# Splitting the layer-0 feed-forward weights into half-precision pairs during the first attention

### Which function is being tuned?

```
x = x + tanh(g_xattn[0]) * L0_xattn(layernorm(x), ctx)
x = x + tanh(g_ffn[0])   * L0_ffn(layernorm(x))     # 16 experts, 4 picked per row, hidden 176
...
def L0_ffn(x):
    combine = top4(softmax(x @ gate_w.T)), normalised
    shared = (silu(x @ sg.T) * (x @ su.T)) @ shared_down.T * sigmoid(x @ shared_gate_vec.T)
    sparse = sum over experts e of (silu(x @ g[e].T) * (x @ u[e].T)) @ down[e].T * combine[:, e]
    return shared + sparse
x = x + tanh(g_xattn[1]) * L1_xattn(...); x = x + tanh(g_ffn[1]) * L1_ffn(...)
```

### Which lines change?

Splitting in units during the attention.

The weights are cut into 16 units of 1507 columns (1216 for one expert, 291 of the shared weights and the gate). For each unit, the sync engine loads it into one buffer in SBUF; each of the 8 group steps of a batch splits an eighth (188 or 189 columns): ScalarE writes the high halves, GpSimd scales by 64 and subtracts; the pair is then stored to HBM as float16, and the next unit is loaded. After the attention the shared pairs are loaded with two transfers and the experts' pairs with sixteen. The splits in normalise and in sparse_ffn and their staging buffers are gone. The ring of projection-weight buffers goes from 3 to 2.

```diff
-        RING = 3
+        RING = 2
...
+        unit = m.sb("unit", [P, HALF_W + EXTRA_W], F32)
+        pair16 = m.sb("pair16", [P, 2, HALF_W + EXTRA_W], F16)
...
+            def load_unit(u):
+                reach(sp, unit_low, G * u)
+                for into, src in units["loads"](unit, u):
+                    sp.dma_start(into, src).then_inc(unit_part, 16)
+                    parts[0] += 16
+
+            def store_unit(u):
+                sp.wait_ge(unit_low, G * (u + 1))
+                for into, src in units["stores"](pair16, u):
+                    sp.dma_start(into, src).then_inc(unit_stored, 16)
+
+            sp.wait_ge(zeros_ready, 1)
+            load_unit(0)
             for q in range(G):
                 reach(sp, wo_low, q - RING + 1)
                 sp.dma_start(wo_stage[q % RING]...).then_inc(wo_loaded[q % RING], 16)
-            sp.wait_ge(zeros_ready, 1)
-            prepare(sp, zeros)
+                if q == RING - 1:
+                    sp.wait_ge(unit_part, parts[0])
+                    sp.sem_inc(unit_ready, 1)
+            units["clear"](sp, zeros)
+            for u in range(B):
+                store_unit(u)
+                if u + 1 < B:
+                    load_unit(u + 1)
+                    sp.wait_ge(unit_part, parts[0])
+                    sp.sem_inc(unit_ready, 1)
+            sp.wait_ge(unit_stored, 32 * B)
+            units["finish"](sp)
...
# GpSimd, at the end of each step (norm_p_last, then scales, come before it)
+                if live(0):
+                    unit_rest(b, g)
+            def unit_rest(b, g):
+                n = n_of(b, g)
+                w, pair = unit[:, slices[g]], pair16[:, :, slices[g]]
+                pool.wait_ge(unit_high, n + 1)
+                nc.gpsimd.tensor_tensor(w, w, r["ws"][:].broadcast_to(w.shape), ALU.mult).then_inc(unit_scaled, 1)
+                pool.wait_ge(unit_scaled, n + 1)
+                nc.gpsimd.tensor_tensor(pair[:, 1, :], w, pair[:, 0, :], ALU.subtract).then_inc(unit_low, 1)
...
# ScalarE, at the end of each step
+                if live(0):
+                    if g == 0:
+                        act.wait_ge(unit_ready, b + 1)
+                        reach(act, unit_stored, b * 32)
+                    nc.scalar.activation(pair16[:, 0, slices[g]], unit[:, slices[g]], ACT.Copy,
+                                         scale=WS).then_inc(unit_high, 1)
...
# sparse_ffn: sync engine, and what TensorE waits for ahead of the experts
-            sp.wait_ge(s["cleared"], 2)
             for e in range(E):
-                reach(sp, s["w_low"], e - 1)
-                sp.dma_start(stage[e % 2][:, 0:DOWN + D], by_expert[:, e, 0:DOWN + D])...
-                sp.dma_start(stage[e % 2][0:HIDDEN - P, DOWN + D:HALF], ...)...
+                sp.dma_start(weights[:, e * EW:(e + 1) * EW], by_expert[:, e, :]).then_inc(s["w_loaded"], 16)
...
-            pe.wait_ge(s["w_low"], E)
+            pe.wait_ge(s["w_loaded"], 16 * E)
...
-                if 5 <= n < 5 + E:
-                    split_high(n - 5)
...
-                if 6 <= n < 6 + E:
-                    split_low(n - 6)
...
# normalise ahead of the feed-forward: no chunks to split, the shared pairs are loaded
+            def load_shared(sp):
+                for i in range(2):
+                    sp.dma_start(flat[i][:], shared16[:, i, 0:SHARED_W]).then_inc(shared_loaded, 16)
+                sp.wait_ge(shared_loaded, 32)
+
+            normalise(nc, r, "f0_n", None, (), load_shared, keep=...)
```

More of the change, by code:

```diff
@@ L34 @@
 EXPERT_W = 2 * (2 * KT * HIDDEN + 2 * D)
+HALF_W = EXPERT_W // 2
+SHARED_W = SHARED_TILES0 * TILE_W
+EXTRA_W = -(-(SHARED_W + KT * (E0 + 1)) // B)
 def blocks_at_most(experts, picks):
@@ L153, in split_weights, with attention0 @@
         return m.sems
-def attention0(nc, r, out_weights, prepare):
+def attention0(nc, r, out_weights, units):
     SCALE = float(DH) ** -0.5
@@ L200, in attention0 @@
         zeros_ready = m.sem("zeros_ready")
+        unit = m.sb("unit", [P, HALF_W + EXTRA_W], F32)
+        pair16 = m.sb("pair16", [P, 2, HALF_W + EXTRA_W], F16)
+        slices = [slice((HALF_W + EXTRA_W) * i // G, (HALF_W + EXTRA_W) * (i + 1) // G) for i in range(G)]
+        unit_part, unit_ready, unit_stored = m.sem("unit_part"), m.sem("unit_ready"), m.sem("unit_stored")
+        unit_high, unit_scaled, unit_low = m.sem("unit_high"), m.sem("unit_scaled"), m.sem("unit_low")
         bq = m.ps("bq", [P, 4, DH], F32)
@@ L259, in _ @@
         def _(sp):
+            parts = [0]
+            def load_unit(u):
[9 more added lines that the diff above has]
+            load_unit(0)
             for q in range(G):
@@ L605, in step @@
                                             ALU.subtract).then_inc(wo_low, 1)
+                if live(0):
[7 more added lines that the diff above has]
+                nc.gpsimd.tensor_tensor(pair[:, 1, :], w, pair[:, 0, :], ALU.subtract).then_inc(unit_low, 1)
+            nc.gpsimd.memset(unit[:], 0.0)
             nc.gpsimd.memset(zeros[:], 0.0).then_inc(zeros_ready, 1)
@@ L975, in sparse_ffn @@
         low = m.sb(f"{tag}_low", [P, 2, 512], F16)
-        stage = [m.sb(f"{tag}_wstage{i}", [P, HALF], F32) for i in range(2)]
         xblk = m.sb(f"{tag}_xblk", [P, FETCH, D], F32)
@@ L1011, in sparse_ffn @@
         bh = [br[:, 0, :], m.ps(f"{tag}_bh", [P, 2 * P], F32)[:]]
-        names = ("g", "u", "silu", "hidden", "whole", "rest", "downed", "added", "w_high", "w_low",
+        names = ("g", "u", "silu", "hidden", "whole", "rest", "downed", "added",
                  "shifted_r", "ex_r", "step", "mask_r", "ranked", "rows_r", "owner_r", "scattered",
-                 "cleared", "x_turned", "xh_r", "xl_r", "gu_r", "act_r", "h_r", "h_turned", "hh_r", "hl_r", "y_r", "y_taken", "combined")
+                 "w_loaded", "x_turned", "xh_r", "xl_r", "gu_r", "act_r", "h_r", "h_turned", "hh_r", "hl_r", "y_r", "y_taken", "combined")
         s = {n: m.sem(f"{tag}_{n}") for n in names}
-        w_loaded = [m.sem(f"{tag}_wloaded{i}") for i in range(2)]
         x_loaded = [m.sem(f"{tag}_xloaded{i}") for i in range(FETCH)]
@@ L1029, in _ @@
             sp.wait_ge(r["prepared"], r["prepared_all"])
-            sp.wait_ge(s["cleared"], 2)
             for e in range(E):
-                reach(sp, s["w_low"], e - 1)
-                sp.dma_start(stage[e % 2][:, 0:DOWN + D], by_expert[:, e, 0:DOWN + D]).then_inc(w_loaded[e % 2], 16)
-                sp.dma_start(stage[e % 2][0:HIDDEN - P, DOWN + D:HALF],
-                             by_expert[0:HIDDEN - P, e, DOWN + D:HALF]).then_inc(w_loaded[e % 2], 16)
+                sp.dma_start(weights[:, e * EW:(e + 1) * EW], by_expert[:, e, :]).then_inc(s["w_loaded"], 16)
             sp.wait_ge(s["scattered"], 16 * B * K)
@@ L1145, in _ @@
         def _(act):
[L1146 to L1149, removed]
             for n in range(STEPS + 1):
@@ L1292, in add_shared @@
                 done.then_inc(s["added"], 1)
[L1294 to L1299, removed]
             shift()
@@ L1366, in _ @@
         def _(pool):
-            for i in range(2):
-                nc.gpsimd.memset(stage[i][:, DOWN + D:HALF], 0.0).then_inc(s["cleared"], 1)
             pool.wait_ge(s["rows_r"], 1)
@@ L1854, in program @@
         by_row = nc.dram_tensor("by_row", (NBLK0 * P, D), F32, kind="Internal").ap()
-        by_expert = nc.dram_tensor("by_expert", (P, E0, EXPERT_W // 2), F32, kind="Internal").ap()
+        by_expert = nc.dram_tensor("by_expert", (P, E0, EXPERT_W), F16, kind="Internal").ap()
+        shared16 = nc.dram_tensor("shared16", (P, 2, B * EXTRA_W), F16, kind="Internal").ap()
+        gw0 = [m.sb(f"gw0_{i}", [P, KT, E0 + 1], F16) for i in range(2)]
         r["prepared"] = m.sem("prepared")
         r["prepared_all"] = 0
-        def prepare(sp, zeros):
+        tiles = t["f0_w"].rearrange("p (j c) -> p j c", c=TILE_W)
@@ new lines, in unit_loads @@
+        def unit_loads(unit, u):
+            gate_up = unit[:, 0:2 * KT * HIDDEN].rearrange("p (k w c) -> p w k c", w=2, k=KT)
+            at = 0
+            while at < HIDDEN:
+                j, c = divmod(u * HIDDEN + at, P)
+                n = min(P - c, HIDDEN - at)
+                for w in range(2):
+                    yield (gate_up[:, w, :, at:at + n],
+                           tiles[:, j, 0:2 * D].rearrange("p (w k c) -> p w k c", w=2, k=KT)[:, w, :, c:c + n])
+                at += n
+            at = 0
+            while at < HIDDEN:
+                j, c = divmod(u * HIDDEN + at, P)
+                half, i = divmod(at, P)
+                n = min(P - c, HIDDEN - at, P - i)
+                first = 2 * KT * HIDDEN + half * D
+                yield unit[i:i + n, first:first + D], tiles[c:c + n, j, 2 * D:]
+                at += n
+            first, to = u * EXTRA_W, min((u + 1) * EXTRA_W, SHARED_W)
+            if first < to:
+                yield unit[:, HALF_W:HALF_W + to - first], t["f0_w"][:, ROUTED0 * TILE_W + first:ROUTED0 * TILE_W + to]
```

(26 more changed lines are left out.)

### What does the profiler show before the change?

How to read it: one execution, slowest core, us unless ns; L and a number is a source line. 1 busy time by engine, 2 the same in 40 slices (tenths; PEclk the granted TensorE clock), 3 DMA queues, 4 the chain that set the end, 5 groups by cost and what they waited for, 6 DMA issues and landing times. The chain is left out here.

```text
span 1833.4 us, 39615 instructions
## 1 busy us (share of the span) xinstructions
PE 1507.3 (82%) x11666; PEld 1164.7 (64%) x11666; DVE 1258.1 (69%) x4545; ACT 1045.0 (57%) x3220; POOL 774.5 (42%) x1204
## 2 busy tenths in 40 slices
PE   0599999999999999994852899950189999599998
PEld 0488888888888888883521577740156666355554
DVE  5599999999999999995731555544445655544444
ACT  4588888888888888883420455530047777122222
POOL 0766666666666666662175000027446553000000
PEclk9999999999999999997876999985579999599999
DMA  7664000000000000001152243333210100000000
GB/s 277 203 188 109 10 0 0 0 0 0 0 0 0 0 0 0 0 2 53 48 166 100 86 123 123 123 96 105 89 36 22 28 21 7 3 1 12 12 11 11
DMA packets 73446, 94.64 MB, mean 52 GB/s; under 512 B 22778, under 2 KB 61050, under 8 KB 71830
## 3 DMA queue, kind: packets, MB, share of 16 engines
q1 hardware_dynamic: 67222, 76.85, 13.5%
q0 software_dynamic: 6144, 16.79, 2.8%
HBM read 62.41 MB, written 39.85 MB: 56 GB/s over the span
## 5 line engine op out<-in xcount | busy, mean ns | idle before, releaser
L666 ACT ACTIVATE prob<-bS,ntop 128x128 f32<-128x128 f32 x512 | 181.1, 369 | 50.1 <-DVE ntop L477 50.1
L574 POOL TENSOR_TENSOR rs<-ve,half 128x6 f32<-128x6 f32 x128 | 177.5, 1387 | 0.0
L1380 POOL DMA_INDIRECT f_xn<-by_row,f_rows x64 | 60.5, 946 | 246.9 <-DMA by_row<-f_yst 227.7
L450 DVE TENSOR_SCALAR qn<-qn,mv,rs 128x128 f32<-128x128 f32 x512 | 144.4, 344 | 6.3 <-POOL rs L574 4.7
L321 PE MATMUL bS<-kT,qT 128*128 128x128 f32 x1024 | 137.1, 277 | 13.0 <-ACT prob L666 12.8
L582 POOL TENSOR_SCALAR kv<-kv,rs,nb 128x128 f32<-128x128 f32 x256 | 132.3, 522 | 27.5 <-POOL nb L577 27.5
L297 PE MATMUL bq<-w,xq 128*128 128x256 f16 x1024 | 133.6, 274 | 7.0 <-DVE xq L422 7.0
L637 ACT ACTIVATE qT<-bqT,vecs 128x256 f32<-128x256 f32 x256 | 134.7, 594 | 3.3 <-PE bqT L281 3.3
L321 PEld LDWEIGHTS bS<-kT,qT 128*128 128x128 f32 x1024 | 125.0, 192 | 16.6 <-issue 14.1
L338 PE MATMUL bO<-pT,kv 128*128 128x256 f32 x512 | 131.9, 380 | 1.9 <-ACT pT L650 1.9
L355 PE MATMUL bY<-wproj,catq 128*128 128x256 f16 x1024 | 132.7, 273 | 0.8 <-DVE catq L497 0.8
(11 more groups left out here) (287 smaller groups left out, 4213.7 us busy)
## 6 DMA issues: line engine op xcount, KB each, us to landing
by_slot<-zeros SPq DMA_DIRECT2D x1, 10112.0 KB, 32.8
f_xblk<-by_slot SPq DMA_DIRECT2D x79, 128.0 KB, 2.2
by_row<-f_yst SPq DMA_DIRECT2D x79, 128.0 KB, 1.7
f_wstage<-by_expert SPq DMA_DIRECT2D x16, 480.0 KB
l_piece<-in_f_w SPq DMA_DIRECT2D x16, 312.0 KB, 2.9
wo_stage<-in_wproj SPq DMA_DIRECT2D x8, 512.0 KB, 4.3
by_expert<-in_f_w SPq DMA_DIRECT2D x18, 128.0 KB, 2.8
x<-in_x SPq DMA_DIRECT2D x1, 2048.0 KB, 8.2
```

The costliest lines, as they stand in the source:

```text
L450: done = nc.vector.tensor_scalar(qn[:, off % 4, h, :], qn[:, off % 4, h, :], mv[:, t, h, 0:1], rs[:, t, h:h + 1], ALU.subtract, ALU.mult)
L574: nc.gpsimd.tensor_tensor(rs[:, t, :], ve[:], r["half"][:, 0:6], ALU.pow).then_inc(rs_ready, 1)
L666: done = nc.scalar.activation(prob[:, t, h, :], bS[:, h, :], ACT.Exp, bias=ntop[:, t, h:h + 1], scale=SCALE, accum_out=total[:, t, h:h + 1])
```

### How long did it take before?

| what | value |
|---|---|
| median time | 1826.24 us |
| profiled execution, its own time | 1835.6 us |
| its span | 1833.4 us |
| PE, DVE, ACT, POOL busy over the span | 82%, 69%, 57%, 42% |
| first attention | about 45 to 843 us |
| normalise, then sparse_ffn begins | 848.5 us, 875.9 us |
| scatter by GpSimd, 64 indirect transfers | 908.7 to 994.8 us |
| expert weight loads issued | nine of sixteen experts by 945.95 us, the tenth at 996.12 us |
| first expert block on ScalarE | 1045 us |
| one attention step (TensorE turns prob at 400.48 and at 406.18 us) | 5.70 us |
| copy into by_expert (128 KB), issue to landing | 2.8 us |

### What was expected?

TensorE was taken to set the pace of the first attention, 651.16 of 670 us busy. 1826 + 85 of costs - 14 of gains gave 1897, lowered for overlap to 1888 us, range 1810 to 1930.

### Did it help?

The edit cost 9.2% of the run time.

The change makes the kernel slower: 1991.52 us median over 10 runs (1986.86 to 1994.89), against 1826.36 us (1806.3 to 1838.8, 10 runs) for the kernel before on the same chip; the ratio is 1.0924, 95% interval 1.0889 to 1.0959. The profiled execution spans 1996.2 us, 162.8 us more than before.

What follows compares the result with a forecast made beforehand.

Steps and rivals of the forecast that it cites:

- GpSimd's place: First attention: two more GpSimd operations a step, about 1.25 us, before the last softmax scaling, delay it past its slack; 30 us.
- the reload: First attention: the single weight buffer's stores and loads take about 10 us; ScalarE stands 4.5 us per unit; 50 us in all.
- loop of two steps: First attention: softmax scaling 1.7 us later against 1.2 us slack, shared over two steps, costs 0.25 us a step.
- The slack of 1 to 1.5 us: First attention: TensorE's slack, taken off the 4.5 us reload stand, leaving 15 times 3.3 us.
- The costs overlap in part: Whole kernel: the added costs partly coincide, so the summed 1897 us was lowered to 1888 us.
- The start: Kernel start: the first unit's loads stand ahead of the projection weights, costing 5 us.
- the 6 us of normalisation: Normalisation after the attention: rows no longer wait for split weights before being scaled, a gain of 6 us.
- the 8 us of the shared part: Shared part: with expert weights loaded early, it loses its waits for them, a gain of some 8 us.
- the long stand of TensorE: TensorE's 40.77 us wait up to 994.91, left in because expert loads had stopped and only the scatter ran.

### Why was the prediction wrong?

The prediction was slower, by about 62 us, to 1888 us with a range up to 1930. The time was 1991.52 us, 165 us more. That it would be slower, and in the first attention, was right; the loop through which GpSimd's work acts was wrong, and both main costs were sized too small: GpSimd's place at 30 us for 70 measured, the reload at 50 us for 70.

**The main cause of the outcome.** The split's slices closed a ring of waits inside one attention step: ScalarE's copy of the turned probabilities, its other copies, its slice, GpSimd's two operations, GpSimd's last softmax scaling, TensorE's turn of the probabilities, and ScalarE's copy again. It takes 6.08 us between ScalarE's copies, where an ordinary step took 5.70 before, and whatever delays any member of it delays every engine: the reload of the single weight buffer once a batch, and ScalarE's 2.46 us of input scaling, whose step went from 6.73 to 8.66 us. A batch went from 47.65 to 58.13 us, and the first attention grew by 173.7 us. With GpSimd's work moved to the other side of the softmax scaling and nobody waiting for the reload, all the work still there, the kernel took 1846.87 us against 1832.69 for the kernel before, and the batch period was 48.23 us.

**GpSimd's place: right cause, wrong ring, less than half the size.** The prediction said that GpSimd's two operations, 1.25 us, and their wait for ScalarE make the last softmax scaling 1.7 us later, against 1.2 us of slack, and shared the rest out over a loop of two steps: 0.25 us a step, 30 us in all. Measured without the reload wait, place and wait together are 4.74 us a batch, 0.59 us a step (52.97 against 48.23 us), and moving the work alone took the kernel from 1991.52 to 1921.75 us, 70 us. The work itself was sized fairly, 1.05 us for 1.25. The step that failed is the loop of two steps: ScalarE's slice stands behind its copies, so the wait for it ties GpSimd to the same step's copy and closes the ring within one step. GpSimd waited 91.1 us of 600 us for those slices. Without the reload wait, making it split the slice of the step before, in the same place, gave 2.31 us a batch back and 30 us of the whole time; moving the work behind the softmax scaling as well gave another 2.43 us a batch and 45 us.

**The reload: the wait was over-sized, its price under-sized.** Said were about 10 us for stores and loads, a stand of 4.5 us, and 3.3 us lost after slack, 50 us in all. The stand was 2.9 us a batch. GpSimd ended 1.2 us behind ScalarE's last slice, and the stores and loads took 7.5 us (243.47 to 250.97) instead of ten; ScalarE came back for the next slice after 5.8 us, as said. The price of the stand was 5.16 us a batch, and taking the wait away alone gave 70 us. The slack of 1 to 1.5 us that I subtracted was TensorE's in the kernel before; in the ring there is none: where ScalarE stood for 2.91 us, that step took 9.25 us, the next 7.21 and the third 8.09, against 6.09, 6.09 and 7.28 without the reload wait.

**"The costs overlap in part": not decided.** The prediction took 9 us off for it. With the other cause away, either cost 75 us (1921.75 against 1846.87 us), and both together cost 145 us, 5 us less than the sum; the batch periods give 4.25, 4.74 and 9.90 us, which is more than the sum. The four runs with the work moved alone spread over 18 us, so an overlap of 9 us is neither shown nor excluded. It was a small term beside the two above.

**The start: 5 us said, 25.6 us measured in the first batch.** ScalarE's first input scaling came 4.0 us later (56.25 for 52.29), which is the term that the prediction meant. Some 10 us go with the two causes above, as the first batch ended 16.0 us late with both away. The prediction had no term for the other 12 us. The trace shows where most of them lie:

```profile
111.96 2.13 POOL L637 TENSOR_TENSOR wproj<-wo_stage,wproj 128x1024 f16<-128x1024 f32 x1 [2.10 <-ACT wproj L674]
...
114.19 1.86 PE L388 MATMUL bY<-wproj,catq 128*128 128x256 f16 x8 [6.44 <-issue]
```

TensorE's first output projection waits in the program for all eight split projection weights. With a ring of two buffers in place of three the eighth is split one step later, its GpSimd part ends at 114.09 us instead of 95.13, and TensorE stands 6.44 us up to 0.10 us behind it; before, the trace shows no wait of it there. The step took 13.75 us instead of 6.71, about 7 us more, and with both other causes away TensorE stood 6.53 us at the same place. A run with three buffers alone was not made, and some 5 us stay open.

**The gains: the 6 us of normalisation came, the 8 us of the shared part did not.** Normalisation got 7.6 us shorter. From the row numbers to the first expert block it took 3.1 us longer, with sixteen split pairs fewer on ScalarE and VectorE. The prediction was right to leave the long stand of TensorE in: TensorE did 32.85 us of work during the scatter after and 32.68 before, whether expert loads ran beside it or not. But then removing other waits from that time is worth nothing either, and I counted them. Behind the scatter the rest of the shared part runs at TensorE's pace of 3.9 us a step, and 12 steps instead of 11 were left.

**The clock.** The granted TensorE clock from 130 to 800 us fell from 1.00 to 0.95 of the 2.4 GHz level, and the mean of the 1024 score matmuls rose from 277 to 301 ns. TensorE had been idle for 99 us of these 670, in gaps of up to 5.1 us. It followed from the waits, as it was 1.00 again with both causes away, but it had a price of its own. The prediction has no term for it. Of the 64 steps from 224.06 us on, 14 show a granted clock of 0.77 to 0.88 and took 6.54 to 7.36 us, all of it TensorE's work; together they are 13 us above 6.09 us each, which makes an estimated 1.6 of the 10.48 us a batch. Without the reload wait 4 of 64 steps were such (an estimate of 0.6 us a batch), with both causes away none. So by these estimates the clock is about 1 us of the 5.16 put down to the reload. The Trainium skill, TensorE: Matmul & The Clock Gate, Part 1, says that the gate between 1.2 and 2.4 GHz is set by how busy the array has lately been. The trace agrees: TensorE stood 3.16 us up to 253.27, and in the step from 254.13 to 261.34 the granted clock was 0.80.

### What carries over to other kernels?

Before giving an engine more work in a tight software pipeline, list what it must deliver behind that work and walk each ring through that delivery back to the new work's own input, the shortest ring above all: an engine that is idle for a third of the time (GpSimd, 431 of 670 us busy) can still set the step by a microsecond in the wrong place. Put such background work behind the deliveries of the step, into the gap where the engine waits anyway, and feed it from the step before, so that no wait for it stands ahead of a delivery. A single buffer that is emptied, stored and refilled once a batch is a wait of its own; slack that was measured in the old pipeline can't be subtracted from it once the new work has tied the engines together, and a stand can cost more than its length where the granted clock falls in the step behind it. When a ring of buffers is made smaller, look at who waits for the last of what it carries.

### What did the runs show of the hardware that I had not expected?

GpSimd issues the 64 indirect scatters 1.27 us apart. For the first 26 us of them TensorE was still busy for 19.83 us; through the later ones the other engines crawl, with nothing in the trace that they wait for. After the change, busy time by stretch:

```profile
1074.00:1100.00 26.00, 19.83 (x118) 11.20 (x117) 14.14 (x22) 4.68 (x8) 19.67 (x19) 1.00 0.26 91
...
1110.00:1160.00 50.00, 9.09 (x21) 2.17 (x21) 1.39 (x2) 0.67 (x2) 35.92 (x38) 0.50 0.28 101
```

TensorE runs 21 matmuls in 50 us. The waits of the shared part, after, from 1042 to 1214 us, name "remote" and "issue":

```profile
ACT f_act L1195 <- remote: 75.5, 3, 54.9
...
PEld f_by L1113 <- issue: 33.1, 14, 4.9
PE f_by L1113 <- issue: 23.6, 12, 3.4
...
DVE f_low L1358 <- issue: 20.6, 3, 14.7
```

The expert loads are not the reason: they were issued by 1052.7 us, with a median of 12.2 us to landing. The stand ends within 10 us of the last scatter in both kernels (994.8 and 1157.2 us; VectorE's next low half at 1002.81 and 1166.80). Whether the scatter causes it, and what in it, was not tried.
